# The q, k, v stage as a static pipeline over tiles, and ffn weights narrowed to bf16 in DRAM

**Profiler page.** The page is one execution under the profiler, slowest core; times in us unless marked ns, Lnnn a source line. Parts: engine busy times, 40 slices in busy tenths (PEclk is TensorE's granted clock), DMA queues, the critical chain, the costliest instruction groups (busy, mean ns, idle before and its releaser), DMA issues. The chain is left out here.

```text
span 2833.5 us, 37949 instructions
## 1 busy us (share of the span) xinstructions
PE 2451.4 (87%) x14016; PEld 1592.4 (56%) x14016; DVE 1481.9 (52%) x2837; ACT 1153.6 (41%) x1820; POOL 1093.1 (39%) x737
## 2 busy tenths in 40 slices
PE   5899977888879999958887799999999982699997
PEld 4666645555534444426665667777777761355553
DVE  2555543343335555529999203444444456477775
ACT  1222214343414444436777303232324232677772
POOL 7647400000016878855444001222212134566651
PEclk9999988999979999987777799999999996799998
DMA  5243323212130121025544501222222129444444
GB/s 208 100 168 113 125 90 126 94 63 93 63 100 28 51 62 55 18 98 196 199 151 138 212 15 45 71 79 74 90 75 89 60 83 260 96 112 112 112 101 115
DMA packets 102536, 293.13 MB, mean 103 GB/s; under 512 B 13761, under 2 KB 55233, under 8 KB 78446
## 3 DMA queue, kind: packets, MB, share of 16 engines
q1 hardware_dynamic: 89134, 237.59, 23.3%
q0 software_dynamic: 13248, 53.48, 8.9%
HBM read 219.38 MB, written 92.64 MB: 110 GB/s over the span
## 5 line engine op out<-in xcount | busy, mean ns | idle before, releaser
L1727 POOL TENSOR_TENSOR e_drive<-e_od,e_coef 128x1536 f32<-128x1536 f32 x16 | 68.4, 4274 | 637.2 <-DVE e_coef L1708 637.2
L2384 DVE TENSOR_TENSOR ef_xs<-e_up_ps,e_silu 128x256 f32<-128x256 f32 x128 | 53.1, 423 | 441.3 <-issue 165.3
L2273 PE MATMUL e_out_ps<-ef_wd_xb,ef_xs 128*128 128x512 f32 x512 | 264.5, 598 | 2.5 <-DVE ef_xs L2384 2.5
L2259 PE MATMUL e_gate_ps<-ef_inv,de_wg 128*128 128x256 f32 x1024 | 246.3, 384 | 17.6 <-DMA ef_inv<-y_t 12.1
L2267 PE MATMUL e_up_ps<-ef_inv,de_wu 128*128 128x256 f32 x1024 | 242.8, 380 | 0.0
L1495 ACT ACTIVATE c_p<-c_s_ps 128x1024 f32<-128x1024 f32 (+1 forms) x160 | 150.1, 938 | 226.0 <-PE c_s_ps L1446 224.0
L2259 PEld LDWEIGHTS e_gate_ps<-ef_inv,de_wg 128*128 128x128 f32 x1024 | 187.1, 192 | 50.2 <-issue 23.1
L2267 PEld LDWEIGHTS e_up_ps<-ef_inv,de_wu 128*128 128x128 f32 x1024 | 195.5, 191 | 26.7
L1382 POOL TENSOR_TENSOR c_total<-c_total,c_p 128x1024 f32<-128x1024 f32 x96 | 200.0, 2083 | 12.8 <-ACT c_p L1495 3.8
L2336 ACT ACTIVATE e_silu<-e_gate_ps 128x256 f32<-128x256 f32 x128 | 46.2, 382 | 340.1 <-PE e_gate_ps L2259 339.8
L376 PE MATMUL a_fw<-a_xt,a_dft 128*128 128x256 f32 x768 | 173.1, 387 | 12.8 <-ACT a_sq L447 12.1
(11 more groups left out here) (264 smaller groups left out, 5200.3 us busy)
## 6 DMA issues: line engine op xcount, KB each, us to landing
a_xf<-in_x_twice SPq DMA_DIRECT2D x16, 1024.0 KB, 6.0
a_xl<-in_x_twice SPq DMA_DIRECT2D x16, 1024.0 KB, 7.8
h<-a_xn SPq DMA_DIRECT2D x16, 1024.0 KB, 10.4
b_x<-h SPq DMA_DIRECT2D x16, 1024.0 KB, 6.9
d_hs<-h SPq DMA_DIRECT2D x16, 1024.0 KB, 7.4
hs<-d_hs SPq DMA_DIRECT2D x16, 1024.0 KB, 4.9
e_hs<-hs SPq DMA_DIRECT2D x16, 1024.0 KB, 4.8
e_res<-h SPq DMA_DIRECT2D x16, 1024.0 KB, 4.8
```

Of the source, the lines that this page charges most:

```text
L1727: self.nc.gpsimd.tensor_tensor(out, od, coef, ALU.mult).then_inc(self.drive_ready, 1)
L2259: last = nc.tensor.matmul(gate_ps[n % 2][:, 0:N], wg[:, c, m * P:(m + 1) * P], y[:, g % 2, c, :], start=(c == 0), stop=(c == HC - 1))
L2273: nc.tensor.matmul(out_ps[t % GT][:], lhs, wo[:, m, 0:H], start=(m == 0), stop=(m == MC - 1))
```

**Timings so far.**

| | before |
|---|---|
| median of 3 runs | 2832.0 us (2831.89 to 2840.41) |
| profiled execution, its own time | 2835.28 us |
| its span | 2833.5 us |
| busy: TensorE | 2451.4 us (87%) |
| busy: VectorE | 1481.9 us (52%) |
| busy: ScalarE | 1153.6 us (41%) |
| busy: GpSimd | 1093.1 us (39%) |

**Computes.**

```python
x = _layernorm(x + _L0_attn_ref(x))        # autocorrelation
x = _layernorm(x + _L0_xattn_ref(x, ...))  # read, q/k/v, attention, write, gated mlp, write
x = _layernorm(x + _L0_ffn_ref(x, ...))    # quantised ffn

# inside _L0_xattn_ref: H = 512, C = 4
y = jnp.einsum('blhc,hoc->bloh', x.reshape(b, l, H, C), W)     # o = 3 outputs of 512
yn = (y - mu) * jax.lax.rsqrt(var + EPS) * gamma + beta        # each output by itself
q = rope(yn_q @ qkv_w[0].T, pos); k = rope(yn_k @ qkv_w[1].T, pos); v = yn_v @ qkv_w[2].T

# inside _L0_ffn_ref: x in bf16, weights whole numbers from -127 to 127
xs = x.astype(jnp.float32) * inv_smooth
q = jnp.clip(jnp.round(xs / scale), -127, 127)
gate_out = (qg @ w_gate.T) * sg * s_wgate; up_out = (qu @ w_up.T) * su * s_wup
inter = jnp.clip(jax.nn.silu(gate_out) * up_out, -10, 10).astype(jnp.bfloat16)
out = (quantised(inter) @ w_down.T) * si * s_wdown
```

**Modification.** The q, k, v stage loses its hardware loop and its pairs: all 16 tiles are written out as steps, in which step s turns and reads tile s, turns y of tile s-1, projects tile s-2 and turns q and k of tile s-3. x gets three buffers, the turned x one; the constants' loads come behind the first x, and the projection weights come in three pieces; a read bank is copied out in one instruction and not in three. In the mlp stage GpSimd's queue writes bf16 copies of the three ffn weights to DRAM (after 2, 5 and 8 tiles) and loads SBUF from them at the end; one of the two `inv` rows and the two first `xb` tiles trade places in SBUF.

```diff
+    STEPS = TILES + 3
+    XB = 3
-        x = sb("x", [P, PAIR, D])
-        xt = sb("xt", [P, PAIR, KX, P])
+        x = sb("x", [P, XB, D])
+        xt = sb("xt", [P, KX, P])
...
+            def load(t):
+                if is_tile(t):
+                    if t >= XB:
+                        sp.wait_ge(tp_filled, x_place[t - XB] + 4)
+                    sp.dma_start(x[:, t % XB, :], h1[t * P:(t + 1) * P, :]).then_inc(x_in[t % XB], 16)
...
+            load(0)
+            sp.dma_start(wr[:], read_w).then_inc(wr_in, 16)
+            sp.dma_start(pos_i[:], pos).then_inc(pos_in, 16)
+            sp.dma_start(freq[:], inv_freq).then_inc(pos_in, 16)
+            load(1)
+            sp.dma_start(gain[:], gains).then_inc(affine_in, 16)
+            sp.dma_start(shift[:], shifts).then_inc(affine_in, 16)
+            for o in range(N_OUT):
+                sp.dma_start(wq[:, o * HC:(o + 1) * HC, :], w_qkv[o * H:(o + 1) * H, :].rearrange("(c p) o -> p c o", p=P)) \
+                    .then_inc(wq_in[o], 16)
+            load(2)
+            for s in range(STEPS):
+                load(s + XB)
+                store_v(s - 2)
...
         @block.tensor
-            step(0)
-            with pe.Fori(1, PAIRS - 1) as g:
-                step(g)
-            step(PAIRS - 1, more=False)
-            turn_qk(PAIRS - 1, 1, step_ring(PAIRS))
+            for s in range(STEPS):
+                project(s - 2, 0)
+                turn_x(s)
+                turn_y(s - 1)
+                project(s - 2, 1)
+                project(s - 2, 2)
+                read(s)
+                turn_qk(s - 3)
...
         @block.scalar
+            def copy_read(t):
+                if is_tile(t):
+                    wait(act, yn_ready, t - 1)
+                    for b in range(4):
+                        act.wait_ge(rd_filled, 4 * t + b + 1)
+                        out = y[:, t % 2].rearrange("p o (b k f) -> p b k o f", b=4, f=FEAT)[:, b]
+                        nc.scalar.activation(out, rd[b % 2][:], ACT.Copy).then_inc(rd_emptied, 1)
...
+            for s in range(STEPS):
+                copy_x(s)
+                copy_y(s - 1)
+                copy_read(s)
+                copy_qk(s - 3)
+                root(s)
...
         @block.vector
+            for s in range(STEPS):
+                normalise(s - 1)
+                rotate(s - 2, 0)
+                rotate(s - 2, 1)
+                take_v(s - 2)
+                statistics(s)
...
 def pass_mlp(...):
                 if t == TILES - 2:
-                    for i in range(2):
-                        sp.wait_ge(up_ready, SLOTS)
-                        sp.dma_start(nxt.inv[:, i, :], ffn_inv[i]).then_inc(nxt.inv_in[i], 16)
+                    sp.wait_ge(up_ready, SLOTS)
+                    sp.dma_start(nxt.inv[0], ffn_inv[0]).then_inc(nxt.inv_in[0], 16)
+                    sp.wait_ge(last_out, 2)
+                    sp.dma_start(nxt.inv[1], ffn_inv[1]).then_inc(nxt.inv_in[1], 16)
...
         @block.gpsimd
             for t in range(TILES - GT):
+                if t in (2, 5, 8):
+                    i = t // 3
+                    nc.gpsimd.dma_start(narrow[i], ffn_w[i]).then_inc(narrow_out, 16)
                 drive(t)
+            pool.wait_ge(up_ready, SLOTS)
+            for t in range(2):
+                pool.wait_ge(h2_out[t], 16)
+                nc.gpsimd.dma_start(nxt.xb[:, t, :], h2[t * P:(t + 1) * P, :]).then_inc(nxt.xb_in[t], 16)
             pool.wait_ge(gate_ready, SLOTS)
-            nc.gpsimd.dma_start(nxt.w_in_up[0][:], ffn_w[0].rearrange("(c p) f -> p c f", p=P)) \
+            pool.wait_ge(narrow_out, 48)
+            nc.gpsimd.dma_start(nxt.w_in_up[0][:], narrow[0].rearrange("(c p) f -> p c f", p=P)) \
                 .then_inc(nxt.w_in[0], 16)
-            pool.wait_ge(up_ready, SLOTS)
-            nc.gpsimd.dma_start(nxt.w_in_up[1][:], ffn_w[1].rearrange("(c p) f -> p c f", p=P)) \
+            nc.gpsimd.dma_start(nxt.w_in_up[1][:], narrow[1].rearrange("(c p) f -> p c f", p=P)) \
                 .then_inc(nxt.w_in[1], 16)
             drive(TILES - 2)
             pool.wait_ge(last_out, 2)
-            for t in range(2):
-                pool.wait_ge(h2_out[t], 16)
-                nc.gpsimd.dma_start(nxt.wd_xb[:, FF // P + t, :], h2[t * P:(t + 1) * P, :]).then_inc(nxt.xb_in[t], 16)
-            nc.gpsimd.dma_start(nxt.wd_xb[:, 0:FF // P, :], ffn_w[2].rearrange("(c p) d -> p c d", p=P)) \
+            nc.gpsimd.dma_start(nxt.wd_inv[:, 0:FF // P, :], narrow[2].rearrange("(c p) d -> p c d", p=P)) \
                 .then_inc(nxt.w_in[2], 16)
             drive(TILES - 1)
```

More of the change, by code:

```diff
@@ L771, in pass_qkv @@
[L771 to L774, removed]
+        x = sb("x", [P, XB, D])
+        xt = sb("xt", [P, KX, P])
+        y = sb("y", [P, 2, N_OUT, H])
+        yn = sb("yn", [P, 2, N_OUT, H])
+        yt = sb("yt", [P, 2, N_OUT * HC, P])
+        stats = sb("stats", [P, 2, N_OUT, 6])
+        mv = sb("mv", [P, 2, N_OUT, 2])
+        var = sb("var", [P, 2, N_OUT])
+        std = sb("std", [P, 2, N_OUT])
@@ L775, in pass_qkv @@
+        rstd = sb("rstd", [P, 2, N_OUT])
+        t1 = sb("t1", [P, 2, H])
+        t2 = sb("t2", [P, 2, H])
+        qk = sb("qk", [P, 2, 2, H])
+        qkt = sb("qkt", [P, 2, 2, HC, P])
+        v = sb("v", [P, 2, H])
         tp = [ps(f"tp{i}", [P, 4, P]) for i in range(3)]
         rd = [ps(f"rd{i}", [P, 4, N_OUT, FEAT]) for i in range(2)]
-        pj = [ps(f"pj{i}", [P, H]) for i in range(3)]
-        wr_in, wq_in, consts_in = sem("b_wr_in"), sem("b_wq_in"), sem("b_consts_in")
+        pj = [ps(f"pj{i}", [P, H]) for i in range(N_OUT)]
@@ L780, in pass_qkv @@
+        wr_in, wq_in = sem("b_wr_in"), [sem(f"b_wq_in{o}") for o in range(N_OUT)]
+        affine_in, pos_in = sem("b_affine_in"), sem("b_pos_in")
         ident_zero, ident_ready = sem("b_ident_zero"), sem("b_ident_ready")
         rope_steps = sem("b_rope_steps")
-        angle_ready, sine_ready, rope_ready = sem("b_angle_ready"), sem("b_sine_ready"), sem("b_rope_ready")
-        x_in = [sem(f"b_x_in{r}") for r in range(PAIR)]
+        angle_ready, sine_ready = sem("b_angle_ready"), sem("b_sine_ready")
@@ L784, in pass_qkv @@
+        x_in = [sem(f"b_x_in{r}") for r in range(XB)]
         tp_filled, tp_emptied = sem("b_tp_filled"), sem("b_tp_emptied")
         rd_filled, rd_emptied = sem("b_rd_filled"), sem("b_rd_emptied")
[L786 to L789, removed]
+        var_ready, std_ready, yn_ready = sem("b_var_ready"), sem("b_std_ready"), sem("b_yn_ready")
+        stat_steps, norm_steps = sem("b_stat_steps"), sem("b_norm_steps")
@@ L790, in pass_qkv @@
         pj_filled, pj_emptied = sem("b_pj_filled"), sem("b_pj_emptied")
         turn_steps = sem("b_turn_steps")
[L792 to L828, removed]
+        qk_ready, v_ready = sem("b_qk_ready"), sem("b_v_ready")
+        qk_out = [sem(f"b_qk_out{r}") for r in range(2)]
+        v_stored = [sem(f"b_v_stored{r}") for r in range(2)]
+        def is_tile(t):
+            return 0 <= t < TILES
@@ L830, in pass_qkv @@
+        x_place, y_place, qk_place, at = {}, {}, {}, 0
+        for s in range(STEPS):
+            for place, t, n in ((x_place, s, 4), (y_place, s - 1, 3), (qk_place, s - 3, 2)):
+                if is_tile(t):
+                    place[t] = at
+                    at += n
         block = ctx.enter_context(nc.Block())
@@ L833, in _ @@
         def _(sp):
[L834 to L858, removed]
@@ L859, in _, with store_v @@
-            for r in range(PAIR):
-                sp.wait_ge(v_stored[r], PAIRS * 16)
+            def load(t):
[3 more added lines that the diff above has]
+                    sp.dma_start(x[:, t % XB, :], h1[t * P:(t + 1) * P, :]).then_inc(x_in[t % XB], 16)
+            def store_v(t):
+                if is_tile(t):
+                    sp.wait_ge(v_ready, t + 1)
+                    sp.dma_start(v_out[t * P:(t + 1) * P, :], v[:, t % 2, :]).then_inc(v_stored[t % 2], 16)
@@ L862, in _ @@
+            load(2)
+            for s in range(STEPS):
+                load(s + XB)
+                store_v(s - 2)
+            for r in range(2):
+                sp.wait_ge(v_stored[r], TILES // 2 * 16)
         @block.gpsimd
@@ L864, in _ @@
             identity(nc, pool, ident[:], ident_zero, ident_ready)
-            def store(g, r):
-                pool.wait_ge(tp_emptied, turned(g, "qk", r))
+            for t in range(TILES):
                 for i, out in enumerate((q_t, k_t)):
[L869 to L876, removed]
+                    pool.wait_ge(tp_emptied, qk_place[t] + i + 1)
+                    pool.dma_start(out[:, t * P:(t + 1) * P].rearrange("(c p) t -> p c t", p=P), qkt[:, t % 2, i]) \
+                        .then_inc(qk_out[t % 2], 16)
+            for r in range(2):
+                pool.wait_ge(qk_out[r], TILES // 2 * 32)
         @block.tensor
@@ L880, in _ @@
             pe.wait_ge(ident_ready, 1)
[L882 to L922, removed]
```

(225 more changed lines are left out.)

81 lines of the change are left out of this document (14 added, 67 removed).

**Forecast.** TensorE was taken to bound the q, k, v stage once its waits are hidden. Steps 60, start 5 and tail 13, less 1 for the copies, gave 77 us less: 2755 us, range 2730 to 2785.

**Outcome.**

| | before | after |
|---|---|---|
| median | 2834.05 us (2831.89 to 2840.41, 4 runs) | 2751.64 us (2744.08 to 2756.89, 4 runs) |
| span of the profiled execution | 2833.5 us | 2750.5 us |

A forecast was written before the change was run, and what follows sets the result against it.

The forecast's parts named there:

- this mechanism: q, k, v stage: with waits hidden under matmuls, TensorE's own 19.2 us per tile sets the step, against 23.15.
- the step of the prediction that put two projections between the turn and the read: q, k, v stage: ScalarE's copies of turned y, a 0.72 us wait, and VectorE's statistics run under matmuls.
- why x came late: q, k, v stage: TensorE waits 5.66 us per pair for x, its buffer freed too late; loading three tiles ahead helps.
- A term mis-sized: the step: q, k, v stage: 19.2 us a tile against 23.15, 3.9 us less, about 60 us over some fifteen full steps.
- A term mis-sized: the start: Start of q, k, v: first x has TensorE wait 26.67 us behind the constants; loading it earlier wins 5 us.
- A term mis-sized: the tail of mlp: End of mlp: down load ends last; as bf16 it ends before the last h2 store lands, 13 us less.
- the narrowing copies are nearly free: Middle of mlp stage: other loads are issued well ahead, so the bf16 weight copies cost 1 us.
- The rival, in which mlp loads wait behind them: mlp stage: narrowing copies make TensorE wait some 10 us at each of three, 30 in all; 2849 us, slower 0.03.
- the other one, a chain from read to turned y longer than the matmuls that hide it: q, k, v stage: chain keeps the step at 23.15 us, no gain; part of the 2849 us case, slower 0.03.

**Why the prediction was right, and which steps of it were wrong.**

**The main cause.** The q, k, v stage became 74.6 us shorter of the 83 us between the two spans; with that stage changed alone the kernel took 2762.58 us, a ratio of 0.9742 (0.9726 to 0.9758). TensorE limits that stage, and the change took all its steady waits away: two tiles went from 46.30 us, 38.44 of them busy, to 36.05 us, all busy. The prediction had this mechanism, that TensorE's own work sets the step once its waits are hidden, and a time of 2755 us with a range of 2730 to 2785; 2751.64 us was measured. It had the cause of one of the two waits wrong, and three of its terms were off; they are told below.

**Two separate waits made up the gain.** One was for x and the other for ScalarE's copies, and a run with either one put right and the other left has a stage of 359 us, between the 390.6 before and the 316.0 after. In the kernel before, with only the store of v moved behind the next load of x, the stage was 359.3 us: 31.3 us won. In the changed kernel, with all three projections ahead of the turns, so that none stands between the turn of y and the read, it was 359.1 us: 43.1 us lost. There the read waits 2.25 us for ScalarE in each of 14 steps, 31.4 us in all, and three of these steps took some 8 us more at a granted clock of 0.86 to 0.89. So the step of the prediction that put two projections between the turn and the read, to hide ScalarE's copies, held. 31.3 and 43.1 make 74.4 of the 74.6 us. The written-out loop and the copy of a read bank in one instruction were not run by themselves; the changed kernel with the projections first has both, and its stage is no shorter than that of the kernel before with the store moved, which has neither.

**A wrong step: why x came late.** The prediction said that TensorE waits 5.66 us per pair of tiles because a buffer of x is freed too late, and that loading three tiles ahead cures it. The two buffers had been free for some 37 and 20 us when such a load was issued. The load stood in SyncE's queue behind the store of v of an earlier pair, which waits for VectorE; that queue waited 352.8 us for v, and for x's buffers only 9.2 us, at the loads of the second pair. Moving the store took the wait away with two buffers as before, and the changed kernel with two buffers and not three took 2749.97 us, as fast as with three. What helped is the place of the load in the queue. The changed kernel also issues the load of x ahead of the store of v, which the prediction does not speak of, so that the wait went as forecast was luck in this step. Whether a third buffer in the old order of the queue would have helped too was not run.

**A term mis-sized: the step.** The prediction took TensorE's own work from the trace before, 38.44 us per pair or 19.2 us a tile, and expected 60 us from the steps. The step is 18.03 us, 5.1 us less than before and not 3.9, and outside its start the stage won about 73 us. The 38.44 us held matmuls that took longer because TensorE had just stood still. Most of it is the clock: in the kernel before, busy time, granted clock and traffic (window, length, TensorE, weight loads, VectorE, ScalarE, GpSimd, clock, DMA share, GB/s) across the wait for x were

```profile
549.00:552.00 3.00, 0.00 (x0) 0.00 (x0) 0.00 (x0) 1.99 (x6) 0.00 (x0) 1.00 0.83 306
552.00:553.19 1.19, 0.00 (x0) 0.01 (x1) 0.00 (x0) 0.00 (x0) 0.00 (x0) 0.80 1.05 441
553.19:554.40 1.21, 1.21 (x6) 1.21 (x7) 0.00 (x0) 0.06 (x1) 0.00 (x0) 0.50 1.02 433
554.40:556.50 2.10, 2.10 (x13) 2.10 (x12) 0.00 (x0) 1.59 (x3) 0.00 (x0) 0.59 0.15 62
556.50:558.50 2.00, 2.00 (x12) 1.35 (x11) 0.00 (x0) 1.67 (x4) 0.04 (x1) 1.00 0.00 0
```

The clock fell from 1.00 to 0.50, from 2.4 to 1.2 GHz, while TensorE waited and rose to 1.00 again while it worked. That activity releases the half clock, and that an idle array falls back to it, is what the Trainium skill states (TensorE: Matmul & The Clock Gate, Part 1: The HAM clock gate); the rows agree. The 16 turns of x behind the wait took 3.37 us; the same 16 take 1.95 us in the changed kernel, where TensorE does not stop in these steps and the clock stays at 1.00. The projection behind them was slower too: 10.87 us for the one shown here, at a clock of 0.96, against 10.46 at 1.00. A smaller part is not the clock: the other 16 turns of x of a pair are broken into pieces of 4, 4 and 8 by short waits for ScalarE.

```profile
510.94 10.87 PE L924 MATMUL b_pj<-b_wq,b_yt 128*128 128x512 f32 x24
...
525.24 0.66 PE L888 MATMUL b_tp<-b_ident,b_x 128*128 128x128 f32 x4 [0.74 <-ACT b_yt L979]
526.63 1.14 PE L888 MATMUL b_tp<-b_ident,b_x 128*128 128x128 f32 x8 [0.74 <-ACT b_yt L979]
```

With the first piece, 0.66 us, they took 2.46 us against 1.95, and the pieces are as long with the store of v moved, where two tiles ran at a clock of 1.00. So of the 38.44 - 36.05 = 2.4 us per pair about 1.8 lie behind the wait for x (1.42 in the turns, 0.4 in the projection) and 0.5 in the broken turns: in this stage a wait of TensorE cost its length and some slower matmuls after it.

**A term mis-sized: the start.** The prediction estimated 5 us from loading x ahead of the constants. Of the 26.67 us that it read as a wait behind the constants, all but 6.94 lie ahead of the stage: from the first memset of the stage to the first turn of x it was 437.71 - 430.77 = 6.94 us and is 433.84 - 428.83 = 5.01 us, 1.9 us won. What was not foreseen: the constants are now loaded behind x, so ScalarE's sine of the positions starts 10.3 us after that memset and not 6.2, and sine and cosine stand ahead of its copies of the turned x, for which TensorE then waits 4.54 us:

```profile
439.10 0.42 ACT L915 ACTIVATE b_sin<-b_ang 128x256 f32<-128x256 f32 x1 [8.98 <-DVE b_ang L986]
...
440.54 1.55 ACT L924 ACTIVATE b_xt<-b_tp 128x512 f32<-128x512 f32 x3
...
441.17 1.12 PE L859 MATMUL b_tp<-b_ident,b_x 128*128 128x128 f32 x4 [4.54 <-ACT b_xt L924]
```

From the first memset to the first projection the stage took 32.7 us before and takes 31.2 us now: 1.5 us won.

**A term mis-sized: the tail of mlp.** The prediction said that the cast load of the down weights ends the stage, that as bf16 it would end ahead of the last store, and that this is worth 13 us. The load did go from 53.0 to 18.4 us, and the store now ends the stage, but the stage won 9.0 us. What was not foreseen: the changed kernel has the first ffn tile in SBUF earlier, so GpSimd's two products for that tile start earlier and fall on VectorE's last state step and the residual addition behind it, which stretch from 1.76 and 2.29 us to 5.52 and 5.95 us on the path to the last store. With the products held back until these two were done, they took 1.76 and 2.29 us again and the mlp stage was 818.3 us, 15.7 us less than before.

**A step that held: the narrowing copies are nearly free.** The prediction gave them 1 us. Each landed in 23 to 24 us, and TensorE was busy 646.11 us in a stretch of 653 us of the mlp stage that holds all three, against 646.13 us in an equal stretch before. The rival, in which mlp loads wait behind them, did not come about, and neither did the other one, a chain from read to turned y longer than the matmuls that hide it: TensorE waited 1.2 us for normalised y in the whole stage.

**The total came out nearer than its terms.** The forecast added 60 us for the steps, 5 for the start and 13 for the tail, less 1 for the copies; measured were about 73, 1.5, 9.0 and nothing that can be seen. What the steps gave beyond the forecast outweighed what the start and the tail lacked, so that the total was only some 5 us off (77 forecast, 82 measured) is in part luck.

**What to carry to other kernels.**

When a load arrives late, look at what its queue waited for before adding a buffer: an in-order queue that has to wait for a store's data holds back every load behind it, and moving the store can do all that another buffer was meant to do. Where the limiting engine feeds small results through another one, put its longest independent work between the hand-over and the next use, and size its step from unbroken runs at the full clock, not from its busy time with waits in it. A faster transfer lets the work behind it start earlier: check which engine that work will meet on the path that ends the stage.

**What the runs showed of the hardware.**

VectorE and GpSimd, each with two inputs in SBUF, took turns by whole instructions. In the changed kernel's tail GpSimd's first product ends at 2313.76 + 5.59 = 2319.35, and the VectorE step that began at 2315.44 ends at 2320.96, 1.6 us after it, where it takes 1.76 us alone; the second product, begun at 2319.31, ends at 2324.90, 3.9 us after that step, where a product takes 4.08 us alone; the next VectorE step, begun at 2321.09, ends at 2327.04, 2.1 us later, where it takes 2.29 us alone. The Trainium skill states it so (SBUF — State Buffer, SBUF: two separate sides): the port pair that the two engines share is locked for a whole instruction and the other engine waits; these times agree. With the products held back, the first one ran beside VectorE's batch-norm statistics in its 4.08 us, while the second, begun at 2321.33 beside the normalisation (a tensor_scalar with one tensor as input), ended at 2326.39, 3.9 us after the normalisation's end at 2322.45: so not every instruction of VectorE held a product up, and one with a single tensor seems to have.

A cast of 8 MB of float32 to 4 MB of bf16 from DRAM to DRAM landed in 23.0 to 23.5 us in the middle of the mlp stage, while the same weights, cast on the way into SBUF in the tail of the kernel before, landed in 38.4, 59.5 and 53.0 us; those three overlapped with one another and with other loads, so the rates of the two ways alone stay open.
